# Expert rows gated as they leave PSUM and added by an indirect DMA into the output, in a gated attention and mixture-of-experts block

**Profiler page.** The page is one execution under the profiler, slowest core; times in us unless marked ns, Lnnn a source line. Parts: engine busy times, 40 slices in busy tenths (PEclk is TensorE's granted clock), DMA queues, the critical chain, the costliest instruction groups (busy, mean ns, idle before and its releaser), DMA issues.

```text
span 293.9 us, 6296 instructions
## 1 busy us (share of the span) xinstructions
PE 237.4 (81%) x1771; PEld 209.6 (71%) x1776; DVE 108.8 (37%) x525; ACT 123.3 (42%) x283; POOL 154.2 (52%) x177
## 2 busy tenths in 40 slices
PE   3569989898898878129999999999999999995000
PEld 2546848568486565109999999999999999995000
DVE  3348376585763738103111111111111111130296
ACT  1252562734627326002444444444444444443391
POOL 5623878888787677500555444555555354456000
PEclk9999999999999999857999999999999999999555
DMA  5991111111111113744677767777677777711796
GB/s 168 391 404 31 48 47 46 50 37 46 48 47 48 37 55 95 209 123 107 206 205 225 218 197 221 212 209 212 202 210 218 211 209 205 227 59 36 263 367 237
DMA packets 31616, 46.93 MB, mean 160 GB/s; under 512 B 5488, under 2 KB 16496, under 8 KB 31328
## 3 DMA queue, kind: packets, MB, share of 16 engines
q1 hardware_dynamic: 26112, 35.45, 39.4%
q0 software_dynamic: 4320, 8.99, 8.9%
q10 hardware_dynamic: 1152, 2.10, 1.9%
HBM read 34.43 MB, written 12.09 MB: 158 GB/s over the span
## 4 chain that ended last, share of the span: by engine, by line
PE 53%; POOL 20%; DVE 8%; issue 7%; DMA 7%; ACT 3%; SPq 1%; ACTq 0%; POOLq 0%; DVEq 0%
PE bank L751 22%; PE bank L761 22%; POOL expert_rows L339 16%; DVE xres L627 3%; PE bank L737 3%; DMA gT<-in_gateT 3%; POOL rstd L312 2%; DMA expert_rows<-n,slot 2%; POOL rstd L308 1%; PE bank L706 1%; PE bank L660 1%; DMA kT<-y_rows 1%; PE bank L676 1%; ACT n L393 1%; PE bank L697 1%
## 5 line engine op out<-in xcount | busy, mean ns | idle before, releaser
L361 POOL DMA_INDIRECT y_rows<-y,dest x71 | 67.9, 957 | 81.4 <-ACT y L432 77.9
L751 PE MATMUL bank<-xT,w_ring 128*128 128x128 f32 x568 | 76.5, 279 | 0.8 <-DVE xT L598 0.8
L761 PE MATMUL bank<-w,hT 128*128 x568 | 74.7, 275 | 0.0
L339 POOL DMA_INDIRECT expert_rows<-n,slot x64 | 63.2, 988 | 18.2 <-issue 18.2
L751 PEld LDWEIGHTS bank<-xT,w_ring 128*128 128x128 f32 x568 | 70.6, 196 | 1.1 <-DVE xT L598 1.1
L427 ACT ACTIVATE hT<-bank 128x512 f32<-128x512 f32 x71 | 42.4, 597 | 67.3 <-PE bank L751 67.3
L761 PEld LDWEIGHTS bank<-w,hT 128*128 128x128 f32 x568 | 69.0, 192 | 0.0
L598 DVE COPY xT<-bank 128x512 f32<-128x512 f32 (+1 forms) x18 | 12.3, 684 | 116.4 <-PE bank L737 116.4
L405 ACT ACTIVATE sT<-bank 128x512 f32<-128x512 f32 x32 | 18.1, 588 | 49.7 <-PE bank L697 49.7
L706 PE MATMUL bank<-sw,sT 128*128 128x128 f32 x256 | 32.4, 280 | 5.1 <-ACT sT L405 5.1
L706 PEld LDWEIGHTS bank<-sw,sT 128*128 128x128 f32 x256 | 29.7, 192 | 7.3 <-ACT sT L405 7.3
(11 more groups left out here) (101 smaller groups left out, 190.4 us busy)
## 6 DMA issues: line engine op xcount, KB each, us to landing
w_ring<-in_w1T SPq DMA_DIRECT2D x71, 256.0 KB, 3.1
x_ring<-expert_rows SPq DMA_DIRECT2D x71, 66.0 KB, 2.3
w<-in_w2T SPq DMA_DIRECT2D x2, 1024.0 KB, 16.0
kT<-y_rows SPq DMA_DIRECT2D x4, 512.0 KB, 5.0
nT<-y_rows SPq DMA_DIRECT2D x4, 512.0 KB, 8.3
out<-xres SPq DMA_DIRECT2D x8, 256.0 KB, 3.9
xres<-in_xP SPq DMA_DIRECT2D x3, 512.0 KB, 10.2
kT<-in_ctxT ACTq DMA_DIRECT2D x3, 512.0 KB, 12.7
```

Of the source, the lines that this page charges most:

```text
L339: pool.indirect_dma_start(out=x_dram[:, :], out_offset=bass.IndirectOffsetOnAxis(ap=slot[:, i, k:k + 1], axis=0), in_=n[:, i, :], in_offse ...
L361: pool.indirect_dma_start(out=y_dram[:, :], out_offset=bass.IndirectOffsetOnAxis(ap=dest[:, b:b + 1], axis=0), in_=y[:, j], in_offset=None ...
L751: last = pe.matmul(ps_up[b % UP_SLOTS][:, cols], w1_ring[:, b % W_RING, cols], xT[:, b // SET % 3, b % SET * P:(b % SET + 1) * P], start=T ...
L761: last = pe.matmul(ps_y[b % 2][:, 0:D], hT[:, b % UP_SLOTS, c * P:(c + 1) * P], w2[:, ds(at + c * D, D)], start=(c == 0), stop=(c == HC - 1))
```

**Starting point.**

| | before |
|---|---|
| time, median of 3 (lowest to highest) | 294.44 us (294.13 to 297.53) |
| the profiled execution's own time | 295.78 us |
| its span | 293.9 us |
| busy: TensorE matmul / VectorE / ScalarE / GpSimd | 237.4 / 108.8 / 123.3 / 154.2 us |
| moved by DMA | 46.93 MB |

**Task.**

```python
x = x + tanh(g_xattn[0]) * xattn(layernorm(x), ctx_1024)     # 4096 tokens of 128, f32
x = x + tanh(g_ffn[0]) * ffn(layernorm(x), ...)

def ffn(x, shared_w1, shared_w2, experts_w1, experts_w2, gate_w):   # 8 experts, top 2, hidden 512
    shared = silu(x_flat @ shared_w1.T) @ shared_w2.T
    gate_logits = x_flat @ gate_w.T
    top_k_gates, top_k_idx = top_k(gate_logits, 2)
    top_k_gates = softmax(top_k_gates, axis=1)
    gates = zeros((T, 8)).at[arange(T)[:, None], top_k_idx].set(top_k_gates)
    h = einsum('td,ehd->teh', x_flat, experts_w1)
    expert_out = einsum('teh,edh->ted', silu(h), experts_w2)
    return shared + einsum('ted,te->td', expert_out, gates)
```

**Patch.** Each row that goes to an expert carries its token number, its first choice and the difference of its two logits. From these the expert stage works out the row's gate (as half of tanh(g_ffn), plus or minus half of it times a tanh of the difference), and ScalarE multiplies by it while it copies the block out of PSUM. SyncE stores `xres`, residual and shared part, to the output group by group before the expert stage. GpSimd's indirect DMA then adds the block's rows to the output in DRAM. No two rows of one expert belong to one token; before an add of a later expert GpSimd waits until the adds of all earlier experts have landed, by a count that it loads from a table. The output has rows beyond the tokens for padding. Reload, combine and last store are gone.

```diff
-    Y_RING = 8
+    Y_OWN = 8
...
+        def y_at(b):
+            if b < Y_OWN:
+                return y_own[:, b]
+            b -= Y_OWN
+            return kT[:, b * D:(b + 1) * D] if b < TILES else nT[:, (b - TILES) * D:(b - TILES + 1) * D]
...
+            for g in range(GROUPS - 2):
+                sp.wait_ge(shared_done, g + 1)
+                sp.dma_start(out_by_token[:, group(g)], xres[:, group(g)]).then_inc(base_stored, 16)
...
-            for j in range(Y_RING):
-                sp.wait_ge(scattered[j], 16 * len(range(j, USED, Y_RING)))
-            for g in range(GROUPS):
-                sp.dma_start(y_in[g].rearrange("p t k d -> p (t k d)"), y_by_token[:, g * K * GW:(g + 1) * K * GW])\
-                    .then_inc(y_loaded[g], 16)
-            for g in range(GROUPS):
-                sp.wait_ge(out_done, g + 1)
-                sp.dma_start(outP[:, group(g)], xres[:, group(g)]).then_inc(stored, 16)
-            sp.wait_ge(stored, 16 * GROUPS)
+            sp.wait_ge(added, 16 * USED)
...
-            def scatter_y(b):
-                j = b % Y_RING
-                pool.wait_ge(dest_done, b + 1)
+            def add_y(b):
+                if b > 0:
+                    landed = pool.value_load(landed_at[0:1, b:b + 1], min_val=16, max_val=16 * b)
+                    pool.wait_ge(added, landed)
+                    pool.sem_inc(may_add, 1)
+                    pool.wait_ge(may_add, b)
                 pool.wait_ge(y_done, b + 1)
-                pool.indirect_dma_start(out=y_dram[:, :],
+                pool.indirect_dma_start(out=outP[:, :],
                                         out_offset=bass.IndirectOffsetOnAxis(ap=dest[:, b:b + 1], axis=0),
-                                        in_=y[:, j], in_offset=None).then_inc(scattered[j], 16)
-
+                                        in_=y_at(b), in_offset=None, compute_op=ALU.add).then_inc(added, 16)
+
+            pool.wait_ge(tables_done, 1)
+            pool.wait_ge(beyond_out, 16)
+            pool.wait_ge(base_stored, 16 * GROUPS)
...
+            def set_gates(s):
+                act.wait_ge(gap_done, s + 1)
+                cols = slice(blocks_of(s)[0], blocks_of(s)[-1] + 1)
+                act.activation(tanh_gap[:, cols], gap[:, cols], ACT.Tanh, scale=0.5).then_inc(gate_done, 1)
+                act.wait_ge(gate_done, 2 * s + 1)
+                act.activation(gate[:, cols], tanh_gap[:, cols], ACT.Identity, bias=half_g[:, :], scale=half_g[:, :])\
+                    .then_inc(gate_done, 1)
...
             def evacuate_y(b):
                 act.wait_ge(y_psum, b + 1)
-                at_least(act, scattered[b % Y_RING], 16 * (b // Y_RING))
-                act.activation(y[:, b % Y_RING], ps_y[b % 2][:, 0:D], ACT.Copy).then_inc(y_done, 1)
+                act.wait_ge(gate_done, 2 * (b // SET + 1))
+                act.activation(y_at(b), ps_y[b % 2][:, 0:D], ACT.Copy, scale=gate[:, b:b + 1]).then_inc(y_done, 1)
...
-            for g in range(GROUPS):
-                combine(g)
```

More of the change, by code:

```diff
@@ L36, in flamingo_gated_moe @@
     ROW = D + 4
-    ID, LATER = D, D + 1
+    ID, FIRST, GAP = D, D + 1, D + 2
     X_RING = 12
     W_RING = 6
-    Y_RING = 8
+    Y_OWN = 8
     UP_SLOTS = 4
@@ L59, in flamingo_gated_moe @@
         x_dram = nc.dram_tensor("expert_rows", ((E + 1) * REGION, ROW), f32, kind="Internal").ap()
-        y_dram = nc.dram_tensor("y_rows", (K * T + PADS * P, D), f32, kind="Internal").ap()
-        y_by_token = y_dram[0:K * T, :].rearrange("(p c) d -> p (c d)", p=P)
+        out_by_token = outP[0:T, :].rearrange("(p c) d -> p (c d)", p=P)
+        out_beyond = outP[T:T + PADS * P, :].rearrange("(p c) d -> p c d", p=P)
         xres = sb("xres", [P, T])
@@ L121, in flamingo_gated_moe @@
         weight_at = sb("weight_at", [1, USED], i32)
[L122 to L127, removed]
+        gap = sb("gap", [P, USED])
+        side = sb("side", [P, USED])
+        half_g = sb("half_g", [P, 1])
+        tanh_gap = sb("tanh_gap", [P, USED])
+        gate = sb("gate", [P, USED])
+        start_f = sb("start_f", [1, USED])
+        landed_at = sb("landed_at", [1, USED], i32)
         dest = sb("dest", [P, USED], i32)
@@ L132, in flamingo_gated_moe @@
         hT = sb("hT", [P, UP_SLOTS, H])
-        y = sb("y", [P, Y_RING, D])
-        y_in = [(kT if g < GROUPS // 2 else nT)[:, g % (GROUPS // 2) * K * GW:(g % (GROUPS // 2) + 1) * K * GW]
-                .rearrange("p (t k d) -> p t k d", k=K, d=D) for g in range(GROUPS)]
+        y_own = sb("y_own", [P, Y_OWN, D])
+        def y_at(b):
[3 more added lines that the diff above has]
+            return kT[:, b * D:(b + 1) * D] if b < TILES else nT[:, (b - TILES) * D:(b - TILES + 1) * D]
         bank = [stack.enter_context(nc.psum_tensor(f"bank{i}", [P, 512], f32)) for i in range(8)]
@@ L180, in flamingo_gated_moe @@
         padded_out = sem("padded_out")
+        beyond_out = sem("beyond_out")
+        base_stored = sem("base_stored")
         gap_done = sem("gap_done")
-        gate_exp = sem("gate_exp")
-        gates_done = sem("gates_done")
+        gate_done = sem("gate_done")
         sup_psum = sem("sup_psum")
@@ L188, in flamingo_gated_moe @@
         x_loaded = [sem(f"x_loaded{j}") for j in range(X_RING)]
-        scattered = [sem(f"scattered{j}") for j in range(Y_RING)]
+        added = sem("added")
+        may_add = sem("may_add")
         w1_in = [sem(f"w1_in{j}") for j in range(W_RING)]
@@ L192, in flamingo_gated_moe @@
         xT_done = sem("xT_done")
-        dest_done = sem("dest_done")
         up_psum = sem("up_psum")
@@ L197, in flamingo_gated_moe @@
         y_done = sem("y_done")
[L198 to L202, removed]
         def at_least(eng, semaphore, value):
@@ L232, in _ @@
             sp.wait_ge(consts_ready, 2)
+            sp.dma_start(out_beyond, pad[:, :, 0:D]).then_inc(beyond_out, 16)
             sp.dma_start(x_dram[E * REGION:E * REGION + SPARE * P, :].rearrange("(i p) d -> p i d", p=P), pad[:, E:, :]).then_inc(padded_out, 16)
+            for g in range(GROUPS - 2):
+                sp.wait_ge(shared_done, g + 1)
+                sp.dma_start(out_by_token[:, group(g)], xres[:, group(g)]).then_inc(base_stored, 16)
             end_reg = [sp.alloc_register(f"sp_end{i}") for i in range(2)]
@@ L257, in load_x @@
                 at_least(sp, xT_psum, (b - X_RING) // SET + 1)
-                at_least(sp, dest_done, b - X_RING + 1)
+                at_least(sp, gap_done, (b - X_RING) // SET + 1)
                 sp.dma_start(x_ring[:, j], x_dram[ds(at, P), :]).then_inc(x_loaded[j], 16)
@@ L266, in _ @@
                 load_x(b)
+            for g in range(GROUPS - 2, GROUPS):
+                sp.wait_ge(shared_done, g + 1)
+                sp.dma_start(out_by_token[:, group(g)], xres[:, group(g)]).then_inc(base_stored, 16)
             for b in range(USED):
@@ L320, in other_constants @@
                 chained(pool.memset(pad[:, :, :], 0.0))
-                chained(pool.memset(pad[:, :, LATER:LATER + 1], -1.0))
+                chained(pool.memset(pad[:, :, FIRST:FIRST + 1], -1.0))
                 chained(pool.memset(n[:, :, D:ROW], 0.0))
-                chained(pool.iota(pad[:, :, ID], pattern=[[P, PADS]], base=K * T, channel_multiplier=1,
+                chained(pool.iota(pad[:, :, ID], pattern=[[1, PADS]], base=T, channel_multiplier=PADS,
                                   allow_small_or_imprecise_dtypes=True))
-                chained(pool.iota(n[:, :, ID], pattern=[[K, TILES]], base=0, channel_multiplier=CHOICES,
+                chained(pool.iota(n[:, :, ID], pattern=[[1, TILES]], base=0, channel_multiplier=TILES,
                                   allow_small_or_imprecise_dtypes=True))
@@ L355, in _ @@
                     scatter_x(s - 1, range(2, G))
-            def scatter_y(b):
-                j = b % Y_RING
-                pool.wait_ge(dest_done, b + 1)
+            def add_y(b):
[4 more added lines that the diff above has]
+                    pool.wait_ge(may_add, b)
                 pool.wait_ge(y_done, b + 1)
-                pool.indirect_dma_start(out=y_dram[:, :],
+                pool.indirect_dma_start(out=outP[:, :],
                                         out_offset=bass.IndirectOffsetOnAxis(ap=dest[:, b:b + 1], axis=0),
-                                        in_=y[:, j], in_offset=None).then_inc(scattered[j], 16)
+                                        in_=y_at(b), in_offset=None, compute_op=ALU.add).then_inc(added, 16)
+            pool.wait_ge(tables_done, 1)
+            pool.wait_ge(beyond_out, 16)
+            pool.wait_ge(base_stored, 16 * GROUPS)
             for b in range(USED):
-                scatter_y(b)
+                add_y(b)
         @block.scalar
@@ L418, in _ @@
                     centre_and_scale(s + 1)
-            act.wait_ge(gap_done, 1)
-            act.activation(gate_e[:, :], gate_d[:, :], ACT.Exp).then_inc(gate_exp, 1)
-            act.preload_act_table(ACT.Silu)
```

(27 more changed lines are left out.)

**Forecast.** TensorE was taken to set the expert stage's pace, with GpSimd keeping up: last add near 273 us, landed near 277, plus 3 us if GpSimd only just fails, so 280 us, range 274 to 290.

**Outcome.**

| | before | after |
|---|---|---|
| median of 10 runs (lowest to highest) | 295.19 us (294.0 to 297.53) | 312.96 us (310.8 to 315.11) |
| span of the profiled execution | 293.9 us | 310.4 us |
| last block copied out of PSUM, start | 268.99 us | 269.55 us |
| last scatter or add, start | 270.76 us | 304.02 us |
| bytes moved by DMA | 46.93 MB | 43.73 MB |

The change made the kernel slower: the ratio is 1.06, 95% interval 1.0556 to 1.0644. It did remove reload, combine and last store, and it moved fewer bytes. TensorE finished when it had before. But GpSimd now starts its last add 34 us after TensorE's last block was copied out, where the old tail, from the last copy out of PSUM on, was 25 us.

What follows compares the result with a forecast made beforehand.

Steps and rivals of the forecast that it cites:

- GpSimd would make up each wait within the expert: Expert stage, GpSimd: time lost at each change of expert is recovered if adds go faster than 1.87 us.
- the bare step of an indirect DMA: GpSimd in the expert stage: bare indirect DMAs go at 0.99 + 0.28 = 1.27 us each.
- 0.6 us of reserve: GpSimd, per add: room left for register load, semaphore handshake and a slower read-modify-write, which no row prices.
- 3 us that it had added for a GpSimd that just falls behind: End of the expert stage: 3 us added in case GpSimd only just fails to keep up, giving 280.
- A change of expert: GpSimd waits for earlier adds to land, 3.4 us; some eight changes, each about 1.5 to 2 us beyond the pace.
- the prediction's strongest way to a slower kernel: Expert stage: load, handshake and accumulate bring an add to 2.2 us, GpSimd bounds, about 315 us; chance of slower 0.11.
- No block waits for an add: Expert stage: y buffers (8 + 64) outnumber the blocks, so TensorE never waits for an add.
- The early store of residual and shared part: Residual store moved early, beside a lightly loaded stage; priced at zero.
- Reload, combine and store: Tail after the last expert rows leave PSUM: removed from the path, 293.9 - 269.3 = 24.6 us of tail.

**Why the prediction was wrong.**

The prediction was 280 us, faster; the kernel took 312.96 us against 295.19, slower by 6%.

**The main cause.** In the kernel with the change, GpSimd's indirect DMA with an addition occupies it for 1.55 us a block, where the plain scatter took 0.96. With the gap of 0.30 us adds then go every 1.85 us, and TensorE makes a block about every 1.87 us. That leaves GpSimd no reserve, and so each wait for the landing of an earlier expert's adds stays in the time to the end. Nine such steps took 48.6 us, 48.6 - 9 x 1.853 = 32 us more than ordinary steps. GpSimd's last add starts at 304.02 us; without the nine waits 140.49 + 70 x 1.853 = 270.2 us would do. Two runs show that it takes both: with the addition alone taken out of the DMA, and all waits kept, the kernel took 281.64 us; with the adds kept and the waits alone made needless, by separate output rows for the first and second choice, it took 285.59 us. Without the addition the landings came sooner too, but of the 32.2 us by which the last DMA started earlier only 9.7 lie in the nine waits, the other 22 in the ordinary steps. Each of the two is below the 295.43 us that the kernel before took on the same chip. The waits only hurt because an add is as slow as the pace.

**The step that failed.** The prediction said that GpSimd would make up each wait within the expert. It took the bare step of an indirect DMA, 1.27 us, from plain scatters, and counted 0.6 us of reserve against the pace of 1.87 us for register load, handshake "and for a slower read-modify-write", none of which it had a row for. The addition alone ate the whole 0.6 us. With plain writes and the same waits the rest of the reasoning held: the last DMA started at 271.84 us, where the prediction had said 273, and the kernel took 281.64 us where it had said 280. That the two times agree so well is partly luck: from the start of the last DMA to the end of the trace took 7.1 us where the prediction had 4, and 3 us that it had added for a GpSimd that just falls behind made up for that.

**The term that was mis-sized.** A change of expert was priced at 1.5 to 2 us beyond the pace, from a landing of 3.4 us, some eight times. There were nine such waits, one of them at the second block, and each cost on average 48.6 / 9 - 1.85 = 3.5 us. From the start of the earlier expert's last add to its landing took 4.55 us on average (3.22 to 7.05), where the prediction had 3.4 from the plain scatter; with plain writes in the same place it took 3.46. Then came a restart that the prediction left to the reserve: 0.84 us from the landing to the next add. With waits on constants, so without register load and second semaphore, it was 0.27 us, and the kernel took 308.71 us.

**The rival that was named**, the prediction's strongest way to a slower kernel, had GpSimd as the bound, and a time of 315 us, near what was measured. But it got there with 2.2 us an add and 2 us a wait; it was 1.85 and 3.5. The register load and the handshake, which it blamed too, add nothing to an ordinary step: without them that step was still 1.85 us.

**What held.** No block waits for an add, and TensorE was busy 120.96 of the 122 us from 140 to 262 us; 0.8 us of idle time near 220 us has no releaser in the trace. Its last block left PSUM at 269.55 us, 0.6 us later than before. The early store of residual and shared part, priced at zero, came close to it: the first add started at 140.49 us, where the first scatter had started at 139.9. But it was not free. The first add started 2.4 us after its block's copy had ended, where a scatter followed by 0.8, because GpSimd waited for the store, which landed only at 139.6 us; with no reserve on GpSimd, nothing in the trace makes those 1.6 us up. Reload, combine and store did go, 24.9 us from the last copy out of PSUM to the end. In their place stand 310.4 - 269.55 = 40.9 us.

**Why the waits are there at all.** The Trainium skill, "DMA: Bandwidth & Descriptors", section "Rules for kernel authors", says that an accumulating DMA reads its destination and writes it later, and that another write which lands in between is lost, so one waits for the earlier DMA's semaphore. No run here left the waits out on shared rows. The same page, section "SWDGE vs HWDGE vs iDMA", says that a DMA can accumulate only when it is issued from GpSimd. No run here tried another engine.

**What to carry to other kernels.**

Price a DMA that adds by a row of a DMA that adds; a plain scatter of the same rows says too little, here by 0.6 us of 1.55. Where a follower engine must wait now and then, compare its own step with the pace of what feeds it: a reserve of 0.6 us per block made up nine waits, a reserve of nothing made up none, and their sum came out at the end of the kernel. Work taken off the tail is only gained if the engine that takes it over ends with the others.

**What the runs showed of the hardware.**

- The addition changes how the DMA is cut. The software queue carried 4320 packets for 64 + 71 plain scatters, 32 each, before and in the run without the addition. With it there were 12272, so (12272 - 64 x 32) / 71 = 144 for an add of 128 rows, with the same bytes. The queue's share of the engines' span went from 9.2% to 19.6%.
- DMA engines were busy for 0.69 of the stretch from 140 to 262 us with plain writes and for 0.87 with adds, at about the same 200 GB/s. The loads of expert weights landed in 4.2 us with the adds and in 3.1 us in the kernel before. TensorE was busy 120.96 of those 122 us with the adds and all of them before.
- An add takes longer to land than a plain write of the same rows in the same place: 4.55 us against 3.46 from its start, on average over the nine waits.
- Register load, semaphore increment and wait on GpSimd cost nothing while it is busy with the DMA before: a step is 1.85 us with and without them. After a wait for a landing they cost 0.57 us: the next add starts 0.84 us after the landing with them, 0.27 us without.
